# A recommendation tower on one core: a second row tile fetched row by row on SyncE, its list loaded first, the top weights' transfers one group of rows later

## The chip, the cores and the metric

The kernel runs on 1 core of one Trainium2 chip. The metric is the device time of one execution in microseconds (us); lower is better. Engines in the profile are PE (TensorE), PEld (TensorE's weight loads), DVE (VectorE), ACT (ScalarE), POOL (GpSimd) and SP (SyncE); SPq and ACTq are the instructions with which SP and ACT issue transfers.

## The reference, cut to what matters

For 512 samples, 26 embedding rows of 64 numbers each are looked up, projected and layer-normed, mixed over the 26 tables into 32 channels, layer-normed again, and joined by a projected dense input; the products of all pairs of the 33 vectors go through a linear layer with a layer norm and then, with the dense input, through a top network of three layers.

```python
e = jnp.stack([tbl_0[ids[:, 0]], tbl_1[ids[:, 1]], ..., tbl_25[ids[:, 25]]], axis=1)

x = layer_norm(dense_t @ Wd.T, gd, bd)
y = layer_norm(jnp.einsum('bnd,ed->bne', sparse_t, Ws), gs, bs)
y = jnp.einsum('bne,pn->bep', y, Wsi)
y = layer_norm(y, gsi, bsi)
y = jnp.swapaxes(y, 1, 2)
T = jnp.concatenate([x[:, None, :], y], axis=1)
Z = jnp.einsum('bnd,bmd->bnm', T, T)
Zflat = Z[:, TRIL_I, TRIL_J]
out = layer_norm(Zflat @ Wl.T, gl, bl)

h = jnp.concatenate([z, r_dense_t], axis=1)
h = jnp.maximum(h @ W_top1 + b_top1, 0.0)
h = jnp.maximum(h @ W_top2 + b_top2, 0.0)
y = h @ W_top3
```

## The kernel before, in words

The 26 tables are joined into one, `tables`; an id plus the first row of its table is the row to fetch. The 512 samples go in 8 chunks of 64. A chunk's 64 x 26 = 1664 rows of 64 numbers (256 bytes) are 13 row tiles of 128 rows, one row in each SBUF partition: `emb[:, chunk, tile, :]`. A chunk has four steps of 16 samples, and `GROUP` says which of its tiles a step takes: 0 to 3, 4 to 7, 8 and 9, 10 to 12. So there are 32 steps, numbered 0 to 31 here; step 31 takes tiles 10, 11 and 12 of chunk 7.

**Who fetches.** GpSimd (L298 to L310) issues one indirect transfer per row tile, in the order chunk, tile; each adds 16 to a semaphore of the chunk and its step (`gath`). The list for it, `idx`, is added up by VectorE in two parts: chunk 0 (L343), then chunks 1 to 7 (L346), for which GpSimd waits ahead of chunk 1. `LONE` names the chunks whose last tile, tile 12, is not fetched in this way. Of these SyncE loads 32 row numbers at a time into registers (L273, a `TENSOR_LOAD` from `lone_idx`, a list in one partition that VectorE adds up at L349) and issues 32 transfers of one row each (L277), each preceded by a small register instruction. Before, `LONE` is chunk 4 alone, so 103 indirect transfers and 128 single rows in four groups.

**SyncE's queue.** It is written out by hand and runs in order: the first ids, the other ids, the list for the single rows, 11 more loads of weights and constants (L255 to L265), the wait for `lone_idx`, 32 rows, the wait for step 0's turned rows, the weights `wl` (L284, 1280 KB), 32 rows, the wait for step 5's turned rows (`et_t` at 6), the six transfers of the top network's weights (L287 to L292), the remaining 64 rows (L293), and the output (L295) when everything is done. The top weights are first needed by ScalarE's `affine` (L721), which waits for all six.

**Who waits for rows.** TensorE's queue is in order too. In slot n it runs `turn_rows(n)` (L857, it transposes the rows of step n), then parts of the linear layer and the top network of earlier blocks of 128 samples (L957 and L961 are the linear layer of a block, L938 and L947 turn its features), `products(n-4)` (L926), and `by_gram(n)` (L868); ahead of `turn_rows(n)` stand `to_channels(n-3)` (L900) and `mix_rows(n-2)` (L886). `turn_rows` waits for the step's gathers and, if the step takes a single-row tile, for all 128 rows of it:

```python
pe.wait_ge(gath[c][w], 16 * (GROUP[w][1] - GROUP[w][0] - lone))
if lone:
    pe.wait_ge(lone_in[LONE.index(c)], 16 * P)
```

Everything that TensorE does later stands behind that wait, and so do ScalarE (it copies what was turned, L657) and VectorE. Behind step 31 come the last block's linear layer and top network: L979, L996, L1008, L1029, L1039, L1047, L1056.

Before the first step TensorE, ScalarE and VectorE prepare the weights: VectorE's first instructions are four fills, the sums of the lists, then `centre` of the weights (L323, L324); TensorE multiplies the dense input (L1065).

Of the kernel before, what the change touches and what calls it, by code (L numbers as in the profile page):

```python
# [9 lines left out]
ALU = mybir.AluOpType  # L10
# [3 lines left out]
P = 128  # L14
# [28 lines left out]
NQ = 4  # L43
NT = NQ + 1

LONE = (4,)
SOME = 32
ROWS = sum(VOCAB)

# [41 lines left out]
def tower(nc, tables, ids, lone_ids, consts, hot, wst, wsi_rows, gs, bs, pair_shifts, wlt,  # L91
          dense_t, wdt, gd, bd, gl, bl, w1, b1, w2, b2, w3, out):
    ctx = ExitStack()
    with ctx:  # L94
        def sb(name, shape, dt=F32):
            return ctx.enter_context(nc.sbuf_tensor(name, shape, dt))

        def sem(name):
            return ctx.enter_context(nc.semaphore(name))

        ids_sb = sb("ids_sb", [P, 2 * NC * TILES], U32)
        idx = sb("idx", [P, NC * TILES], U32)
        lone_sb = sb("lone_sb", [1, 2 * P * len(LONE)], U32)
        lone_idx = sb("lone_idx", [1, P * len(LONE)], U32)
        const_sb = sb("const_sb", [P, P + TILES * TOUCH])
# [104 lines left out]
        ld_lone, lone_ok = sem("ld_lone"), sem("lone_ok")  # L210
        lone_in = [sem(f"lone_in{c}") for c in LONE]
        idx_ok, wc_ok, mix_ok, row_ok, fill_ok, m_ok, wg_ok, bits_ok = [
# [37 lines left out]
        @block.sync  # L250
        def _(sp):
            sp.dma_start(ids_sb[:, 0:2 * TILES], ids[:, 0:2 * TILES]).then_inc(ld_first, 16)
            sp.dma_start(ids_sb[:, 2 * TILES:], ids[:, 2 * TILES:]).then_inc(ld_ids, 16)
            sp.dma_start(lone_sb[:, :], lone_ids).then_inc(ld_lone, 16)
            sp.dma_start(wsi_sb[:, :, :], wsi_rows).then_inc(ld_wsi, 16)  # L255
            sp.dma_start(dn[:, :, :], dense_t).then_inc(ld_x, 16)
            sp.dma_start(wd_sb[:, :, :], wdt).then_inc(ld_x, 16)
            sp.dma_start(bs_sb[:, :], bs).then_inc(ld_ws, 16)
            sp.dma_start(gs_sb[:, :], gs.broadcast_to([P, E])).then_inc(ld_ws, 16)
            sp.dma_start(w1_sb[:, 3:5, :], w1[:, 3:5, :]).then_inc(ld_dense, 16)  # L260
            sp.dma_start(b1_c, b1).then_inc(ld_dense, 16)
            sp.dma_start(gd_c, gd).then_inc(ld_vec, 16)
            sp.dma_start(bd_c, bd).then_inc(ld_vec, 16)
            sp.dma_start(pp_sb[:, :, :], pair_shifts).then_inc(ld_pp, 16)
            sp.dma_start(hot_sb[:, :, :, :], hot).then_inc(ld_pp, 16)  # L265

            def fetch_rows(times):

                for _ in range(times):
                    at = SOME * fetched[0]  # L270
                    i, r = divmod(at, P)
                    fetched[0] += 1
                    _, rows = nc.values_load_multi_w_load_instructions(  # L273
                        lone_idx[0:1, at:at + SOME], engines=[mybir.EngineType.SP], min_val=0, max_val=ROWS - 1,
                        skip_runtime_bounds_check_because="an id is that of a row of its table")
                    for j, row in enumerate(rows):
                        sp.dma_start(emb[r + j:r + j + 1, LONE[i], TILES - 1, :],  # L277
                                     tables[bass.DynSlice(row, 1), :]).then_inc(lone_in[i], 16)

            fetched = [0]  # L280
            sp.wait_ge(lone_ok, 1)
            fetch_rows(1)
            sp.wait_ge(et_t, 1)
            sp.dma_start(wl_sb[:, :, :], wlt).then_inc(ld_wl, 16)  # L284
            fetch_rows(1)
            sp.wait_ge(et_t, 6)
            sp.dma_start(gl_c, gl).then_inc(ld_top, 16)  # L287
            sp.dma_start(bl_c, bl).then_inc(ld_top, 16)
            sp.dma_start(b2_c, b2).then_inc(ld_top, 16)
            sp.dma_start(w3_c, w3).then_inc(ld_top, 16)  # L290
            sp.dma_start(w1_sb[:, 0:3, :], w1[:, 0:3, :]).then_inc(ld_top, 16)
            sp.dma_start(w2_sb[:, :, :], w2).then_inc(ld_top, 16)  # L292
            fetch_rows(P * len(LONE) // SOME - fetched[0])  # L293
            sp.wait_ge(y_ok, NK)
            sp.dma_start(out, y_sb[:, :]).then_inc(out_ok, 16)  # L295
            sp.wait_ge(out_ok, 16)

        @block.gpsimd  # L298
        def _(pool):
            pool.wait_ge(idx_ok, 1)  # L300
            for c in range(NC):
                if c == 1:
                    pool.wait_ge(idx_ok, 2)
                for w, (t0, t1) in enumerate(GROUP):
                    for t in range(t0, t1 - (w == NW - 1 and c in LONE)):
                        at = c * TILES + t
# [6 lines left out]
        def _(dve):  # L313
# [14 lines left out]
            def build_mix(w):  # L328

                t0, t1 = GROUP[w]  # L330
                if w == 0:
# [10 lines left out]
            dve.wait_ge(ld_first, 16)  # L342
            nc.vector.tensor_tensor(idx[:, 0:TILES], ids_sb[:, 0:TILES], ids_sb[:, TILES:2 * TILES], ALU.add).then_inc(idx_ok, 1)  # L343

            dve.wait_ge(ld_ids, 16)
            nc.vector.tensor_tensor(idx[:, TILES:], ids_sb[:, 2 * TILES:(NC + 1) * TILES],  # L346
                                    ids_sb[:, (NC + 1) * TILES:], ALU.add).then_inc(idx_ok, 1)
            dve.wait_ge(ld_lone, 16)
            nc.vector.tensor_tensor(lone_idx[:, :], lone_sb[:, 0:P * len(LONE)], lone_sb[:, P * len(LONE):],  # L349
                                    ALU.add).then_inc(lone_ok, 1)  # L350
            dve.wait_ge(ld_wst, 16)
            centre(wc[:, :], wst_sb[:, :], sums[:, 0:1], [P, E], E)
            nc.vector.nop().then_inc(wc_ok, 1)
# [470 lines left out]
        def _(pe):  # L824
# [23 lines left out]
            def turn_rows(m):  # L848
                c, w = divmod(m, NW)
                lone = w == NW - 1 and c in LONE  # L850
# [3 lines that stand above are left out]
                if m:  # L854
                    pe.wait_ge(qe_done, m)
                for i, (t, _) in enumerate(pairs(w)):
                    last = nc.tensor.transpose(  # L857
                        etp[:, i, :], emb[:, c, t:t + 2, :].rearrange("p t d -> p (t d)"), ident)
                last.then_inc(et_t, 1)
# [415 lines left out]
```

## Time and profile before

| what | value |
|---|---|
| median of 3 runs | 168.81 us (168.36 to 170.68) |
| the profiled execution | 168.31 us |
| its span (first to last recorded instruction) | 166.5 us |
| busy share of the span | PE 92%, PEld 71%, DVE 68%, ACT 60%, POOL 59% |
| mean granted TensorE clock | 0.979 of full speed |
| single-row transfers on SyncE / indirect transfers on GpSimd | 128 / 103 |

The profiled execution spends 1.8 us outside its span. A share is busy time over the span; a busy PE is not PE at its peak, and POOL's and SP's own issuing work is partly not counted as busy. Times in the trace are counted from the start of the span.

### The profile page before, as it was taken

Reading aid. Unit: us, or ns where it says so; the run is one execution under the profiler, and the core shown is the slowest. Engines: PE = TensorE matmul, PEld = TensorE weight load, DVE = VectorE, ACT = ScalarE, POOL = GpSimd, SP = SyncE. Lnnn points to the kernel's source line nnn. Section 1 sums busy time; section 2 is a strip of 40 time slices with the busy share of each in tenths; the row PEclk is TensorE's granted clock in tenths of the full one; section 3 lists DMA queues with packets and bytes.
Section 4 is the critical chain, followed back from the end, with each engine's and each line's share of the span. In section 5 each row is a group of like instructions: output and inputs, shape, how many; then the busy total and the mean of one; then the engine's idle time right before and its main releaser. Section 6 shows DMA issues by size and latency. Waiting matters only on the chain.

```text
span 166.5 us, 5662 instructions
## 1 busy us (share of the span) xinstructions
PE 152.7 (92%) x2155; PEld 118.0 (71%) x2155; DVE 112.4 (68%) x319; ACT 100.1 (60%) x292; POOL 98.3 (59%) x107
## 2 busy tenths in 40 slices
PE   7398798898888997999999999999999899989994
PEld 6184454565567776877789888767998777779883
DVE  3627562657878979956975898569488766985520
ACT  3201335677878786765796689558767766653221
POOL 3777777777777777777777777777777600000000
PEclk9956999999999999999999999999999999999999
DMA  5831137111742111111111111111111100000000
GB/s 126 290 98 26 26 68 308 25 32 33 203 167 31 29 24 37 29 24 34 25 28 29 34 28 24 31 28 28 32 28 24 35 0 4 2 6 4 0 0 0
DMA packets 6609, 8.32 MB, mean 50 GB/s; under 512 B 3395, under 2 KB 4293, under 8 KB 6454
## 3 DMA queue, kind: packets, MB, share of 16 engines
q0 software_dynamic: 3296, 3.38, 10.3%
q1 hardware_dynamic: 2998, 4.41, 8.4%
q8 instruction: 17, 0.28, 0.7%
q10 hardware_dynamic: 288, 0.17, 0.4%
q14 instruction: 10, 0.08, 0.1%
HBM read 7.95 MB, written 0.00 MB: 48 GB/s over the span
## 4 chain that ended last, share of the span: by engine, by line
POOL 56%; issue 18%; PE 17%; DMA 3%; DVE 1%; ACT 1%; POOLq 1%
POOL emb L307 56%; DMA emb<-in_tables,idx 2%; PE ps L957 2%; PE ps L1019 2%; PE ps L1029 2%; PE ps L979 2%; PE ps L886 1%; PE ps L900 1%; PE ps L1039 1%; DMA ids_sb<-in_ids 1%; PE ps L1047 1%; PE ps L926 1%; PE ps L1008 1%; POOLq L94 1%; PE ps L1056 1%
## 5 line engine op out<-in xcount | busy, mean ns | idle before, releaser
L307 POOL DMA_INDIRECT emb<-in_tables,idx x103 | 98.1, 952 | 33.7 <-issue 31.1
L673 ACT ACTIVATE vsq<-ps 128x512 f32<-128x512 f32 x32 | 19.2, 599 | 14.3 <-PE ps L900 13.9
L886 PE MATMUL ps<-mix,es 128*64 128x64 f32 (+5 forms) x320 | 25.3, 280 | 0.0
L886 PEld LDWEIGHTS ps<-mix,es 128*64 128x64 f32 x320 | 19.9, 136 | 5.3 <-DVE es L435 0.8
L868 PE MATMUL ps<-gram,et 128*128 128x128 f32 (+1 forms) x112 | 20.6, 300 | 3.1 <-ACT et L657 2.7
L900 PE MATMUL ps<-u,wg 64*128 64x128 f32 x256 | 22.9, 297 | 0.2
L900 PEld LDWEIGHTS ps<-u,wg 64*128 64x128 f32 x256 | 16.8, 186 | 7.5 <-issue 5.0
L451 DVE TENSOR_TENSOR T<-ps,r 128x512 f32<-128x512 f32 x32 | 21.8, 680 | 0.1
L441 DVE TENSOR_REDUCE ss<-vsq 128x16 f32<-128x512 f32 x32 | 21.1, 659 | 0.0
L632 ACT ACTIVATE ps<-shift 128x512 f32<-128x512 f32 x32 | 19.2, 600 | 0.0
L868 PEld LDWEIGHTS ps<-gram,et 128*128 128x128 f32 x112 | 14.9, 190 | 5.5 <-ACT et L657 4.5
L926 PEld LDWEIGHTS ps<-T 128*32 128x32 f32 x1024 | 12.2, 110 | 9.3 <-issue 8.7
L417 DVE TENSOR_TENSOR qe<-ps,emb 128x256 f32<-128x256 f32 (+2 forms) x32 | 11.7, 366 | 10.5 <-PE ps L868 10.4
L685 ACT ACTIVATE zs<-ps 128x136 f32<-128x136 f32 x32 | 9.1, 283 | 13.9 <-PE ps L926 13.8
L926 PE MATMUL ps<-T 128*32 128x34 f32 x1024 | 15.2, 198 | 2.2 <-issue 2.2
L857 PE MATMUL ps<-const_sb,emb 128*128 128x128 f32 x56 | 12.9, 300 | 0.8 <-DMA emb<-in_tables,idx 0.5
L657 ACT ACTIVATE et<-ps 128x256 f32<-128x256 f32 x32 | 12.2, 381 | 2.4 <-PE ps L857 2.4
L667 ACT ACTIVATE u<-ps 128x256 f32<-128x256 f32 x32 | 12.0, 376 | 0.1
L435 DVE TENSOR_TENSOR es<-emb,rstd 128x256 f32<-128x256 f32 (+2 forms) x32 | 11.5, 361 | 0.0
L429 DVE RECIPROCAL rstd<-std 128x4 f32<-128x4 f32 (+2 forms) x32 | 5.4, 169 | 7.7 <-ACT std L662 6.8
L423 DVE TENSOR_REDUCE var<-qe 128x4 f32<-128x256 f32 (+2 forms) x32 | 10.5, 329 | 0.1
L662 ACT ACTIVATE std<-var,eps 128x4 f32<-128x4 f32 (+2 forms) x32 | 9.3, 291 | 1.2 <-DVE var L423 1.1
(137 smaller groups left out, 220.0 us busy)
## 6 DMA issues: line engine op xcount, KB each, us to landing
emb<-in_tables SPq DMA_DIRECT2D x128, 0.2 KB
emb<-in_tables,idx POOLq DMA_INDIRECT x103, 2.4
wl_sb<-in_wlt SPq DMA_DIRECT2D x1, 1280.0 KB, 6.4
w_sb<-in_w SPq DMA_DIRECT2D x2, 512.0 KB, 4.8
w_sb<-in_w SPq DMA_DIRECT2D x1, 768.0 KB
dn<-in_dense_t SPq DMA_DIRECT2D x1, 512.0 KB, 3.8
wsi_sb<-in_wsi_rows SPq DMA_DIRECT2D x1, 208.0 KB, 3.3
hot_sb<-in_hot SPq DMA_DIRECT2D x1, 160.0 KB
```

The source lines that it names most:

```text
L307: nc.gpsimd.indirect_dma_start(emb[:, c, t, :], None, tables, bass.IndirectOffsetOnAxis(ap=idx[:, at:at + 1], axis=0),).then_inc(gath[c][w ...
L441: nc.vector.tensor_reduce(ss[:, m % 2, :], vsq[:, m % 2, :].rearrange("p (s q) -> p s q", s=WIN), AX.X, ALU.add).then_inc(ss_ok, 1)
L451: nc.vector.tensor_tensor(T[:, c % 2, WIN * w:WIN * (w + 1), 2:C].rearrange("p (h s) q -> p h s q", h=2), vp[m % 2].rearrange("p h (s q) - ...
L632: nc.scalar.activation(vp[m % 2].rearrange("p h (s q) -> p h s q", s=HALF), shift[:, :].unsqueeze(1).unsqueeze(1).broadcast_to([P, 2, HALF ...
L657: nc.scalar.activation(et[:, m % 2, :, :], etp, ACT.Copy).then_inc(et_c, 1)
L667: nc.scalar.activation(u[:, m % 2, :], up, ACT.Copy).then_inc(u_copied, 1)
L673: nc.scalar.activation(vsq[:, m % 2, :].rearrange("p (h c) -> p h c", h=2), vp[m % 2], ACT.Square).then_inc(sq_ok, 1)
L857: last = nc.tensor.transpose(etp[:, i, :], emb[:, c, t:t + 2, :].rearrange("p t d -> p (t d)"), ident)
L868: last = nc.tensor.matmul(qp[:, at:at + 2 - lone, :], et[:, m % 2, i, :], gram[:, D * lone:], start=True, stop=True)
L886: last = nc.tensor.matmul(up[D * h:D * h + D, PROJ * s0:PROJ * (s0 + ns)], es[:, c % 2, t, :], mix[:, t, at:at + ns, :].rearrange("p b q - ...
L900: last = nc.tensor.matmul(vp[m % 2][:, h, at:at + HP // 2], wg[rows, :], u[rows, m % 2, at:at + HP // 2], start=False, stop=(at > 0), skip ...
L926: last = nc.tensor.matmul(gp[32 * j:32 * j + 32, C * g:C * (g + 1)], T[:, c % 2, s, 2:C], T[:, c % 2, s, :], start=True, stop=True)
```

## The change

Chunk 7 joins `LONE`. Its tile 12, the last row tile of the program, is then no longer fetched by GpSimd but by SyncE as 128 single rows, after the 128 of chunk 4. The list for single rows is twice as long; its load goes ahead of the load of the other ids, and VectorE adds it up ahead of the list for chunks 1 to 7. Behind `wl` two groups of rows go out in place of one, so the top weights' transfers come one group later. The last call, `fetch_rows(P * len(LONE) // SOME - fetched[0])`, is unchanged in its text and now issues five groups in place of two.

```diff
-LONE = (4,)
+LONE = (4, 7)
@@ sync
             sp.dma_start(ids_sb[:, 0:2 * TILES], ids[:, 0:2 * TILES]).then_inc(ld_first, 16)
+            sp.dma_start(lone_sb[:, :], lone_ids).then_inc(ld_lone, 16)
             sp.dma_start(ids_sb[:, 2 * TILES:], ids[:, 2 * TILES:]).then_inc(ld_ids, 16)
-            sp.dma_start(lone_sb[:, :], lone_ids).then_inc(ld_lone, 16)
@@ sync
             fetch_rows(1)
             sp.wait_ge(et_t, 1)
             sp.dma_start(wl_sb[:, :, :], wlt).then_inc(ld_wl, 16)
-            fetch_rows(1)
+            fetch_rows(2)
             sp.wait_ge(et_t, 6)
@@ vector
             nc.vector.tensor_tensor(idx[:, 0:TILES], ids_sb[:, 0:TILES], ids_sb[:, TILES:2 * TILES], ALU.add).then_inc(idx_ok, 1)
 
+            dve.wait_ge(ld_lone, 16)
+            nc.vector.tensor_tensor(lone_idx[:, :], lone_sb[:, 0:P * len(LONE)], lone_sb[:, P * len(LONE):],
+                                    ALU.add).then_inc(lone_ok, 1)
             dve.wait_ge(ld_ids, 16)
             nc.vector.tensor_tensor(idx[:, TILES:], ids_sb[:, 2 * TILES:(NC + 1) * TILES],
                                     ids_sb[:, (NC + 1) * TILES:], ALU.add).then_inc(idx_ok, 1)
-            dve.wait_ge(ld_lone, 16)
-            nc.vector.tensor_tensor(lone_idx[:, :], lone_sb[:, 0:P * len(LONE)], lone_sb[:, P * len(LONE):],
-                                    ALU.add).then_inc(lone_ok, 1)
```

On SyncE's queue, first at its start, in the difference of the two programs (- before, + changed; `lone_sb` takes the list for single rows):

```order
 L250 UNCONDITIONAL_BRANCH
 L252 DMA ids_sb<-in_ids 128x26
-L253 DMA ids_sb<-in_ids 128x182
-L254 DMA lone_sb<-in_lone_ids 1x256
+L253 DMA lone_sb<-in_lone_ids 1x512
+L254 DMA ids_sb<-in_ids 128x182
 L255 DMA wsi_sb<-in_wsi_rows 128x416
 L256 DMA dn<-in_dense_t 128x1024
```

The two loads change places, and the list's has twice the length.

Then on the same queue, behind the second group of rows (`L277 ISA` is the register instruction of a row, `L277 DMA` its transfer):

```order
 L277 ISA
 L277 DMA emb<-in_tables 1x64
+L273 TENSOR_LOAD lone_idx
+L277 ISA
+L277 DMA emb<-in_tables 1x64
```

Here one register load and 32 such pairs are new ahead of the top weights' first transfer (L287); behind the old end of the rows, right ahead of the output's transfer, three more loads and 96 pairs are new. In all SyncE has 544 rows in place of 284.

On VectorE, near its start:

```order
 L341 MEMSET T 128x128
 L343 ISA idx<-ids_sb 128x26
-L346 ISA idx<-ids_sb 128x182
-L349 ISA lone_idx<-lone_sb 1x256
+L346 ISA lone_idx<-lone_sb 1x512
+L349 ISA idx<-ids_sb 128x182
 L323 TENSOR_REDUCE sums<-wst_sb 128x1
 L324 SCALAR_TENSOR_TENSOR wc<-sums,wst_sb 128x128
```

The two sums change places. TensorE's and ScalarE's rows are the same in both programs, and GpSimd has 102 indirect transfers in place of 103.

## Rows read from the trace of the kernel before

**Rows 1.** The page: busy time, share of the span and instructions of each engine.
```profile
PE 152.7 (92%) x2155; PEld 118.0 (71%) x2155; DVE 112.4 (68%) x319; ACT 100.1 (60%) x292; POOL 98.3 (59%) x107
```
**Rows 2.** The page: the chain that ended last, its shares by engine.
```profile
POOL 56%; issue 18%; PE 17%; DMA 3%; DVE 1%; ACT 1%; POOLq 1%
```
**Rows 3.** The chain in order of time: start us, us, what.
```profile
126.23 0.94 POOL emb L307
127.48 3.74 DMA emb<-in_tables,idx
...
133.79 0.76 PE ps L886 x8
134.55 0.37 PE ps L857 x2
...
164.01 0.61 PE ps L1056 x4
```
**Rows 4.** Timeline of PE at steps 30 and 31: start us, us, what.
```profile
131.27 0.33 PE L857 MATMUL ps<-const_sb,emb 128*128 128x128 f32 x1 [0.53 <-DMA emb<-in_tables,idx]
...
134.48 0.44 PE L857 MATMUL ps<-const_sb,emb 128*128 128x128 f32 x2
```
**Rows 5.** POOL's last transfer in its timeline, and all 103 by line.
```profile
131.24 0.94 POOL L307 DMA_INDIRECT emb<-in_tables,idx  x1 [0.30 <-issue]
...
DMA to landing us min/median/max: 2.3/2.4/3.9
```
**Rows 6.** Timeline of SP's queue: start us, us, what; neighbours of one line merged.
```profile
9.31 13.48 SPq L277 DMA_DIRECT2D emb<-in_tables  x32
...
25.48 13.39 SPq L277 DMA_DIRECT2D emb<-in_tables  x32
...
40.31 1.57 SPq L290 DMA_DIRECT2D vec<-in_w  x1
...
42.40 0.52 SPq L292 DMA_DIRECT2D w_sb<-in_w  x1
45.19 28.77 SPq L277 DMA_DIRECT2D emb<-in_tables  x64
```
**Rows 7.** SP's queue at the fourth and at the last row group's ends; its register loads; all its rows.
```profile
60.65 0.68 SPq L277 DMA_DIRECT2D emb<-in_tables  x2
...
73.73 0.23 SPq L277 DMA_DIRECT2D emb<-in_tables  x1
...
L273 SPq TENSOR_LOAD <-lone_idx x4: 2054/2062/2169, 7.0 to 58.3; - x4
...
L277 SPq DMA_DIRECT2D emb<-in_tables x128: 224/228/304, 9.3 to 73.7; - x128
```
**Rows 8.** Landing: the output (issue, SP's wait), the first ids (issue to landing).
```profile
164.94 0.24 SPq L295 DMA_DIRECT2D out<-y_sb  x1
...
SPq L94 <- DMA out<-y_sb: 0.9, 1, 0.9
...
ids_sb<-in_ids SPq DMA_DIRECT2D x1, 13.0 KB, 1.8
```
**Rows 9.** DVE's timeline at the start; POOL and PE at step 12; ACT L721.
```profile
3.69 0.27 DVE L349 CUSTOM_DVE_ANT_0 lone_idx<-lone_sb 1x256 uint16<-1x256 uint16 x1
...
56.02 0.94 POOL L307 DMA_INDIRECT emb<-in_tables,idx  x1 [0.30 <-issue]
...
61.54 0.44 PE L857 MATMUL ps<-const_sb,emb 128*128 128x128 f32 x2
...
L721 ACT ACTIVATE zn<-ps,vec x10: 448/462/482, 84.7 to 158.3; 128x128 f32<-128x128 f32 x10
```
**Rows 10.** Stretches with PE alone: stretch, length, PE busy, granted clock, DMA share, GB/s.
```profile
5.93:8.40 2.47, 0.00 (x1) 1.00 0.84 270
8.40:15.40 7.00, 6.72 (x23) 0.51 0.28 66
15.40:20.00 4.60, 3.04 (x14) 1.00 0.15 30
```

## The prediction

> **What bounds the kernel now.** I read the page's busy shares first, then the chain that ended last, then the queues of PE, POOL and SP around the last steps. PE is busy 92% of the span, POOL only 59% [rows 1], yet the chain runs through POOL for 56% of the span and through its issue gaps for another 18% [rows 2]. Both are true, since the two are nearly in balance. POOL issues a gather every 1.25 us (126.23 to 127.48 in the chain [rows 3]), and PE, which starts its steps late behind the preparation, catches up with it only near the end: the gather issued at 127.48, the last that step 30 needs, ends a wait of PE's at 131.27, and that wait is only 0.53 us [rows 3, 4]. From there on the chain is PE's: step 31's rows are turned at 134.5, right behind L886 and with no wait, and the linear layer (L957) stands next in the queue [rows 3, 4]. So the end is set by PE's queue from 131.27 on, and the last gather, issued at 131.24 and landed some 2.4 us later at 133.6 [rows 5], is 0.9 us early for its use at 134.5.
>
> **What the removed gather is worth: nothing.** It is the 103rd, behind the gather of 127.48 that still ends step 30's wait. POOL is done 1.25 us earlier, but nothing waits for that. If step 31 had been waiting for it unseen, the gain could reach at most PE's whole distance between the two turns less its own work, and since the chain shows L886 ending where L857 begins [rows 3], I take 0.
>
> **What SP's new rows cost.** This is the term that decides. A group on SP is one register load of 2.06 us [rows 7] and 32 transfers. The third group's first transfer is at 45.19 and the fourth's at 60.65 [rows 6, 7], so a group takes 15.46 us. (Check: the two groups together last 28.77, and 28.77 - 15.46 = 13.31 for the 32 rows of the fourth; the first group's 32 took 13.48 and the second's 13.39 [rows 6].) Before, SP is never kept waiting ahead of its rows: each piece of its queue follows the one before within its own issue time, so its whole order can be laid out by adding. Moving the top weights one group later exchanges two pieces of that sum and leaves the fourth group's last transfer where it was, at 73.73 [rows 7]. Chunk 4's rows are thus no later than before, and its step 19 did not wait for them. Chunk 7 adds four groups behind them: 73.73 + 4 x 15.46 = 135.57 for the issue of the last row. PE wants that row at 134.48. The queue is late before any landing is counted.
>
> The landing of a single row is not shown by itself. Its nearest row is the output, one partition and 2 KB: issued at 164.94, 0.24 us of issue and 0.9 us of wait, 1.14 us [rows 8]. The far end is the first ids, 128 partitions, 1.8 us [rows 8]. I take 1.2 us, near the output's. The last row is then in at 136.8, and PE waits 136.8 - 134.5 = 2.3 us at L857 of step 31.
>
> The Trainium skill, page "DMA: Bandwidth & Descriptors", section "Anatomy of one DMA", puts a fixed cost of about 2.0 us on each transfer, most of it the receipt of the write, on GpSimd's path. By that figure the wait would be 3.1 us instead of 2.3 and the total 171.4 instead of 170.6; the output's 1.14 us speaks against taking it for one row on SP's path.
>
> **How much of the wait reaches the end.** Queued behind the waiting instruction on PE are L957, L926 and L868 of the same slot and then the whole tail up to 164.01 [rows 3]. ScalarE's copy of the turned rows and VectorE's work of step 31 hang on it as well. PE has no other work to do meanwhile, since its queue is in order. Behind 134.55 the chain is PE nearly throughout, so there is no slack in which to get the wait back. All 2.3 us count. The same reasoning shields the estimate from the small edits: the end is now set by SP's clock, 135.57 plus landing, and what PE loses before 134.5 only shortens its wait.
>
> **The other edits, with one answer.** The longer list costs VectorE 0.27 us or up to twice that, and the ids' load goes one issue later, so the sum for chunks 1 to 7 and the weights' `centre`, which stands right behind 3.69 + 0.27 now [rows 9], end some 0.2 to 0.5 us later. That can move PE's first steps by as much; the cover is PE's 0.53 us wait at 131.27 [rows 4] and, now, the wait at step 31 behind it. POOL needs the second sum only ahead of its 14th gather, at some 3.0 + 13 x 1.25 = 19 us. If the cover were gone it would cost at most 0.5. The top weights go out 15.46 us later: the last is issued at 57.9 in place of 42.4 [rows 6], while their first use is at 84.7 [rows 9]. Their bytes now run beside the gathers of 54 to 63 us. There PE turns step 12 at 61.54, whose last gather was issued at 56.02 and was in at some 58.4 [rows 5, 9]: 3.1 us of cover. I take 0; the other end is a shift of step 12 that the waits above take in again.
>
> **Sum.** Against the profiled execution: 168.31 + 0 (gather) + 2.3 (step 31) + 0 (edits) = 170.6. The median of the runs is 0.5 above the profiled one, so the forecast is 168.81 + 2.3 = 171.1. Its own bounds: landing 1.14 to 1.8 gives 2.2 to 2.9; groups at the first one's pace add 4 x (13.48 - 13.31) = 0.7, giving 3.6; and if the 1.57 us for L290 [rows 6] does not come back (its neighbours take some 0.4), everything behind is 1.15 earlier, giving 1.1. So 169.9 to 172.4. A difference within 2% of this kernel, 3.4 us, is about what a measurement can't tell from no change.
>
> **Rival 1: the pause costs PE its clock.** In the preparation PE stood for 2.47 us (5.93 to 8.40) at the full grant; then the grant fell to 0.51, 1.2 GHz, for the 7.0 us to 15.40, though PE was busy 6.72 of these, and was back at 2.4 GHz behind that [rows 10]. The new pause at step 31 is 2.3 us, of the same length, and what follows is the densest part of the program. If it happens again, work of up to 7 us runs at half speed: 3.5 us at most, and I take 2.4 since a shorter cold stretch is possible. Time: 171.1 + 2.4 = 173.5 (172.3 to 175). Against it: this is one event in one trace, and that fall came when short work with a further gap of 0.3 us stood around it; here the work before the pause and behind it is dense.
>
> The Trainium skill, page "TensorE: Matmul & The Clock Gate", Part 1, says that the throttled clock is the default, that only activity releases it and an idle array falls back. By that rule alone an array idle for long enough is slow again, which is this rival; that the grant did fall behind 2.47 us here agrees with it.
>
> **Rival 2, on the other side: the rows are in time and the time stays.** The mechanism is SP's pace. It takes effect if the four added groups are shorter by 2.3 us together, that is 18 ns of the 0.42 us a row; or half of it from L290's stall going and the other half from the pace. For it: the fourth group (13.31) was in fact faster than the first (13.48), as less other traffic ran beside it. Against it: a row's issue has a median of 228 ns and a least of 224 [rows 7], so there is no such reserve in the transfers. Past the point where the last row is in by 134.5 nothing more is gained, because PE is not waiting there: 168.3 to 168.9, not slower. A gain would need the wait at 131.27 to shrink too, 0.5 at most.
>
> **Rival 3: SP falls further behind.** 128 more single transfers follow without the break that the top weights gave, and L290's 1.57 us shows that the issue can be held up [rows 6]. Held up once more per group by 1.15, the wait is 2.3 + 4.6 = 6.9: 175.7. Against it: the 64 rows from 45.19 on show no such hold.
>
> **How the numbers follow.** Forecast, rows late and clock kept: 0.51. Rival 1: 0.33. Rival 2: 0.10. Rival 3: 0.04. Another 0.02 is for an unforeseen gain. Slower by over 2% (172.2): nearly all of rival 1, 0.31, rival 3, 0.04, and 0.04 from the upper edge of the forecast, together 0.39; faster by over 2% 0.02; the remainder within 2% 0.59. The range 169.6 to 174.3 holds the forecast's own range and most of rival 1, and leaves out rival 2, the top of rival 1 and rival 3.
>
> **What would show it.** In the changed profile: SP's last row issued at 135.6, the fourth group's at 73.7; PE idle at L857 of step 31 for some 2.3 us, released by a row of `emb`; POOL's last gather at about 130.0; PE's wait at step 30 unchanged within 0.5; the top weights' last issue at 57.9 with no wait at L721. Rival 1 is right if the granted clock falls under 1 behind step 31. The prediction is wrong if L857 of step 31 does not wait, if it waits but the end moves by less, or if a wait appears at step 19 or in the preparation that lasts to the end.

## The result and the profile after

The changed kernel takes 170.12 us in the median of 20 runs (169.54 to 174.08), the kernel before 168.06 us (167.58 to 170.68): ratio 1.0112, 95% interval 1.0088 to 1.0135, slower by 1.1%. The interval leaves out 1, so a change well under 2% could be told from none here, which the prediction had doubted. The execution whose profile follows took 172.54 us, above that median, because in some executions TensorE's granted clock falls behind the new pause; the ratios leave most of those executions out, and the medians and ranges of runs don't.

The ends of the rows that set the time, first in the timeline of TensorE (start us, us, what, idle time before it and its releaser):

```profile
131.18 0.33 PE L857 MATMUL ps<-const_sb,emb 128*128 128x128 f32 x1
...
133.62 0.83 PE L886 MATMUL ps<-mix,es 128*64 128x128 f32 x10
137.48 0.66 PE L857 MATMUL ps<-const_sb,emb 128*128 128x128 f32 x2 [3.03 <-issue]
137.79 2.06 PE L957 MATMUL ps<-wlm_hi,zf_hi 128*128 128x512 f32 x4
139.64 1.39 PE L957 MATMUL ps<-wlm_lo,zf_hi 128*128 128x512 f32 x4
140.96 0.46 PE L926 MATMUL ps<-T 128*32 128x34 f32 x32
```

Step 30 starts as it did, at 131.18 against 131.27 [rows 4], but its wait of 0.53 us is gone. Step 31 starts at 137.48, 3.0 us later than at 134.48 [rows 4], and ahead of it stands one wait of 3.03 us. Its releaser is given as "issue", since the profile does not follow a single row's semaphore; what released it must be read from SyncE's queue:

```profile
5.08 1.49 SPq L262 DMA_DIRECT2D vec<-in_gd  x1
...
10.31 13.48 SPq L277 DMA_DIRECT2D emb<-in_tables  x32
23.84 0.37 SPq L284 DMA_DIRECT2D wl_sb<-in_wlt  x1
26.48 28.67 SPq L277 DMA_DIRECT2D emb<-in_tables  x64
55.20 0.37 SPq L287 DMA_DIRECT2D vec<-in_gl  x1
...
56.56 0.43 SPq L290 DMA_DIRECT2D vec<-in_w  x1
...
57.51 1.30 SPq L292 DMA_DIRECT2D w_sb<-in_w  x1
61.08 75.37 SPq L277 DMA_DIRECT2D emb<-in_tables  x160
```

The rows run to 61.08 + 75.37 = 136.45, so the last is issued at 136.45 - 0.23 = 136.22, and step 31 starts 1.26 us after that. Compared with [rows 6], the first row is 1.0 us later, behind a hold at L262 (1.49 us in place of some 0.43), the hold at L290 (1.57 us) is gone and one at L292 (1.30 us) has come. The five groups from 61.08 on take (75.37 - 13.3) / 4 = 15.5 us each, as computed.

The granted clock, in stretches of the trace around the new pause (stretch, length, PE busy, PEclk, DMA share, GB/s):

```profile
136.00:137.00 1.00, 0.00 (x0) 0.94 0.00 1
137.00:138.00 1.00, 0.52 (x3) 0.50 0.00 0
138.00:139.00 1.00, 1.00 (x4) 0.50 0.00 0
139.00:140.00 1.00, 1.00 (x3) 0.50 0.00 0
140.00:141.00 1.00, 1.00 (x8) 0.85 0.00 0
```

It fell from 2.4 to 1.2 GHz late in the pause and came back during the linear layer: from L857 to L926 of this slot the trace has 140.96 - 137.48 = 3.48 us, before 136.72 - 134.48 = 2.24, so the fall cost 1.24 us in this execution.

VectorE's timeline at the start, beside [rows 9]:

```profile
2.72 0.41 DVE L346 CUSTOM_DVE_ANT_0 lone_idx<-lone_sb 1x512 uint16<-1x512 uint16 x1
4.31 0.25 DVE L349 CUSTOM_DVE_ANT_0 idx<-ids_sb 128x182 uint16<-128x182 uint16 x1 [1.18 <-DMA ids_sb<-in_ids]
4.48 0.28 DVE L323 TENSOR_REDUCE sums<-wst_sb 128x1 f32<-128x128 f32 x1
```

GpSimd's 102nd gather in the kernel before; in the changed kernel the last one that step 30 needs, then all of its indirect transfers by line (ns least/median/most, first and last start), beside [rows 5]:

```profile
130.00 0.94 POOL L307 DMA_INDIRECT emb<-in_tables,idx  x1 [0.30 <-issue]
```

```profile
128.00 0.94 POOL L307 DMA_INDIRECT emb<-in_tables,idx  x1 [0.31 <-issue]
...
L307 POOL DMA_INDIRECT emb<-in_tables,idx x102: 940/944/1171, 3.1 to 130.5; - x102
```

ScalarE's `affine` by line, beside [rows 9]:

```profile
L721 ACT ACTIVATE zn<-ps,vec x10: 449/464/483, 85.2 to 162.5; 128x128 f32<-128x128 f32 x10
```

VectorE's last sum of the lists ends at 4.31 + 0.25 = 4.56 in place of 3.96, the first rows are turned at 17.88 in place of 17.30, and the top weights' first use is at 85.2 against 84.7 [rows 9]. GpSimd's last gather, the 102nd, starts at 130.5, 0.5 later than the 102nd of before at 130.0.

### The profile page after: what moved, and what is told of

Read it like the earlier page. It is cut to its first block, busy times and chain, and to the rows that moved or that the text cites. A ratio compares the mean times of both kernels' runs of the same rounds, so it can differ in the third digit from the quotient of the medians.

```text
span 170.7 us, 6049 instructions
## 1 busy us (share of the span) xinstructions
PE 153.4 (90%) x2155; PEld 118.8 (70%) x2155; DVE 112.5 (66%) x319; ACT 100.2 (59%) x292; POOL 97.8 (57%) x106
## 4 chain that ended last, share of the span: by engine, by line
PE 74%; ACT 11%; DVE 7%; issue 5%; DMA 2%; SPq 0%; DVEq 0%; ACTq 0%
PE ps L900 11%; PE ps L868 10%; PE ps L886 9%; PE ps L957 6%; PE ps L926 5%; PE ps L1019 5%; PE ps L857 4%; PE ps L1047 3%; PE ps L1084 3%; ACT vsq L673 3%; PE ps L1101 3%; PE ps L1065 2%; ACT et L657 2%; PE ps L1029 2%; PE ps L979 2%
## 5 line engine op out<-in xcount | busy, mean ns | idle before, releaser
L886 PE MATMUL ps<-mix,es 128*64 128x64 f32 (+5 forms) x320 | 25.3, 280 | 0.0
L886 PEld LDWEIGHTS ps<-mix,es 128*64 128x64 f32 x320 | 19.9, 136 | 5.3 <-DVE es L435 0.8
L900 PE MATMUL ps<-u,wg 64*128 64x128 f32 x256 | 22.9, 297 | 0.2
L900 PEld LDWEIGHTS ps<-u,wg 64*128 64x128 f32 x256 | 16.8, 186 | 7.5 <-issue 5.0
L926 PEld LDWEIGHTS ps<-T 128*32 128x32 f32 x1024 | 12.2, 110 | 9.3 <-issue 8.7
L685 ACT ACTIVATE zs<-ps 128x136 f32<-128x136 f32 x32 | 9.1, 285 | 15.5 <-PE ps L926 15.3
L926 PE MATMUL ps<-T 128*32 128x34 f32 x1024 | 15.2, 198 | 2.2 <-issue 2.1
L857 PE MATMUL ps<-const_sb,emb 128*128 128x128 f32 x56 | 13.1, 304 | 3.3 <-issue 3.0
L857 PEld LDWEIGHTS ps<-const_sb,emb 128*128 128x128 f32 x56 | 6.2, 142 | 5.9 <-issue 4.1
```

Of the source, the lines that this page charges most:

```text
L857: last = nc.tensor.transpose(etp[:, i, :], emb[:, c, t:t + 2, :].rearrange("p t d -> p (t d)"), ident)
L886: last = nc.tensor.matmul(up[D * h:D * h + D, PROJ * s0:PROJ * (s0 + ns)], es[:, c % 2, t, :], mix[:, t, at:at + ns, :].rearrange("p b q - ...
L900: last = nc.tensor.matmul(vp[m % 2][:, h, at:at + HP // 2], wg[rows, :], u[rows, m % 2, at:at + HP // 2], start=False, stop=(at > 0), skip ...
L926: last = nc.tensor.matmul(gp[32 * j:32 * j + 32, C * g:C * (g + 1)], T[:, c % 2, s, 2:C], T[:, c % 2, s, :], start=True, stop=True)
```

## The experiments

The theory at the start of this stage: the end is set by the arrival of SyncE's last row for step 31 and nothing else of the change; a fall of the granted clock comes on top in some executions. The rivals: the edits of order cost the time; the tail has slack; the removed gather is worth something that the late rows hide; the clock has no part. Every ratio below is to the kernel before as it ran beside that experiment: its medians were 168.62 us beside e1 to e4, 168.72 beside e5 to e8 and 168.02 beside e9 to e12.

### e1: the two edits of order alone

```diff
-LONE = (4, 7)
+LONE = (4,)
```

(against the changed kernel.)

> The two edits of order (list loaded and added up first, top weights one group of rows later) with chunk 4 alone fetched row by row. Theory (the end is set by SyncE's last row for step 31): nothing of the change's time comes from these edits, ratio to the kernel before 0.998 to 1.002. Rival (the later preparation or the moved top weights cost the time): ratio 1.008 to 1.012, and a later L857 in steps 30 and 31 in the trace.

Measured: ratio 0.9995 (0.9969 to 1.0021), median 168.55 us. The edits of order do not bring the change's time. VectorE's `centre` (L323) does start later with them, at 4.3 to 4.6 in the traces with the new order (e7 aside) against 3.9 to 4.1 with the old. What of that reaches PE is less clear: the first rows are turned at 17.43 to 17.93 with the new order and at 17.30 to 17.77 with the old. In e1 they are turned at 17.81, and PE still waits at step 30, as the line below shows. So its own lateness sets nothing there. Why the gather itself is in 0.7 us later than in the trace before is not shown; GpSimd's first gather starts at 3.04 in both.

```profile
131.94 0.33 PE L857 MATMUL ps<-const_sb,emb 128*128 128x128 f32 x1 [0.77 <-DMA emb<-in_tables,idx]
```

### e2: eight rows in one transfer

```diff
+                    if fetched[0] == P * len(LONE) // SOME:
+                        rows = rows[:SOME - 8]
+                        sp_last = sp.dma_start(emb[P - 8:P, LONE[i], TILES - 1, :],
+                                               tables[0:8, :]).then_inc(lone_in[i], 16)
                     for j, row in enumerate(rows):
...
-                    pe.wait_ge(lone_in[LONE.index(c)], 16 * P)
+                    pe.wait_ge(lone_in[LONE.index(c)], 16 * (P if c == 4 else P - 7))
```

> The changed kernel, but the last 8 rows of chunk 7's tile come in one transfer of 8 neighbouring rows of the table, so that part of the lookup is left out (partitions 120 to 127 hold other rows). SyncE issues 7 transfers fewer, 7 x 0.42 = 2.9 us, and its last row at 133.3 in place of 136.2. Theory: the wait at L857 of step 31 shrinks from 3.0 to 0.1 or less, no fall of the granted clock follows, ratio to before 0.998 to 1.002. Since the last gather stays removed, this also prices it: at nothing. Rival (the removed gather is worth up to 1.25 us once the rows are in time): 0.993 to 0.996. Rival (more single transfers slow the gathers or the engines): still over 1.005.

Measured: 1.0015 (0.9991 to 1.004), median 168.66 us. SyncE's last group ends at 122.20 + 9.97 = 132.17, and step 31 starts with no wait, right behind `mix_rows` (L886 in the original; this kernel's line numbers are 4 higher):

```profile
122.20 9.97 SPq L281 DMA_DIRECT2D emb<-in_tables  x24
```

```profile
130.72 0.33 PE L861 MATMUL ps<-const_sb,emb 128*128 128x128 f32 x1
...
133.16 0.83 PE L890 MATMUL ps<-mix,es 128*64 128x128 f32 x10
133.92 0.44 PE L861 MATMUL ps<-const_sb,emb 128*128 128x128 f32 x2
134.11 1.18 PE L961 MATMUL ps<-wlm_hi,zf_hi 128*128 128x512 f32 x4
```

With some 2.9 us taken from SyncE, the loss is gone. The gather is still removed and there is no gain, so the rival of a hidden gain falls too: 0.993 to 0.996 was expected of it, and the interval ends at 0.9991. And 248 single rows beside the gathers cost nothing that can be measured. This one trace has step 31 0.56 us earlier than the trace before, but the runs of the two kernels show no such difference.

### e4: eight rows more

```diff
+        extra = sb("extra", [8, D])
...
+                    if fetched[0] == P * len(LONE) // SOME:
+                        for j, row in enumerate(rows[:8]):
+                            sp.dma_start(extra[j:j + 1, :],
+                                         tables[bass.DynSlice(row, 1), :]).then_inc(lone_in[i], 16)
...
-                    pe.wait_ge(lone_in[LONE.index(c)], 16 * P)
+                    pe.wait_ge(lone_in[LONE.index(c)], 16 * (P if c == 4 else P + 8))
```

> The changed kernel with 8 more single rows, fetched into a tile of their own ahead of the last group and waited for with it: 8 x 0.42 = 3.4 us more on SyncE. Theory: every microsecond of SyncE's lateness reaches the end, so L857 of step 31 starts at about 140.9, and the median is 3.4 us above the changed kernel's without the clock's part (ratio to before about 1.031), up to 1.05 with it, since the longer pause of some 6.4 us makes the fall of the clock the rule. Rival (the tail has slack and only part of a wait counts): ratio under 1.022.

Measured: 1.0385 (1.0326 to 1.0444), median 175.45 us (173.68 to 175.95). In the trace SyncE's last group ends at 126.29 + 12.25 = 138.54, so its last row is issued at 138.31, and step 31 starts 1.25 us after that, behind a pause of 5.08 us:

```profile
122.74 3.46 SPq L279 DMA_DIRECT2D extra<-in_tables  x8
126.29 12.25 SPq L282 DMA_DIRECT2D emb<-in_tables  x32
```

```profile
139.56 0.66 PE L862 MATMUL ps<-const_sb,emb 128*128 128x128 f32 x2 [5.08 <-issue]
139.88 2.06 PE L962 MATMUL ps<-wlm_hi,zf_hi 128*128 128x512 f32 x4
141.73 1.91 PE L962 MATMUL ps<-wlm_lo,zf_hi 128*128 128x512 f32 x4
143.57 0.68 PE L931 MATMUL ps<-T 128*32 128x34 f32 x32
```

The start was expected at 140.9 and is 1.3 earlier: the 8 rows took 3.46 us, as computed, but the 32 behind them took 12.25 in place of 13.3, and the fourth group's first row went out at 60.62 in place of 61.08. Why that last group was quicker stays open. The rest is as expected: the tail has no slack, and the clock makes the loss larger than the lateness. L862 to L931 takes 4.01 us against 2.24, and the grant was 0.50 from 139 to 144.

### e3 and e8: the pause filled with dummy products

```diff
+                if m == N - 1:
+                    pe.wait_ge(qe_done, m)
                 if lone:
+                    if m == N - 1:
+                        for _ in range(10):
+                            nc.tensor.matmul(ps[:, 0, 0:E], wg[:, :], wg[:, :], start=True, stop=True)
                     pe.wait_ge(lone_in[LONE.index(c)], 16 * P)
```

(e8 has 4 in place of 10.)

> The changed kernel with 10 dummy products of TensorE (some 2.7 us at 2.4 GHz) ahead of the wait for step 31's single rows, into a bank that the step overwrites. Theory (two costs: the wait, and a fall of the granted clock behind it in some executions): the idle time at L857 nearly vanishes but step 31 starts as late as before the edit, at about 137.5 in the trace, the granted clock stays 1.00 behind it, and the runs lose their upper group (171.4 to 174.1), all lying at 169.5 to 170.5; ratio to before 1.009 to 1.013 with a smaller spread. Rival (the clock has no part in it): the same spread of runs as the changed kernel's, up to 174.

Measured for e3: 1.0137 (1.0096 to 1.0177), runs from 170.16 to 171.68 with a median of 170.45. No run comes near 174, which fits the two-cost theory, but the lowest is 0.6 above the changed kernel's lowest. The trace shows why:

```profile
59.23 75.38 SPq L277 DMA_DIRECT2D emb<-in_tables  x160
```

```profile
133.33 0.83 PE L891 MATMUL ps<-mix,es 128*64 128x128 f32 x10
134.09 2.50 PE L857 MATMUL ps<-wg 128*128 128x128 f32 x20
136.43 0.38 PE L862 MATMUL ps<-const_sb,emb 128*128 128x128 f32 x2
```

SyncE's rows ran to 59.23 + 75.38 = 134.61 here, with no hold at any small transfer. The last was issued at 134.38 and, by the 1.26 us of the other traces, in at 135.64. The dummies kept PE until 136.4, so they cost 0.8 in this execution.

> The changed kernel with 4 dummy products (1.0 us) in place of 10 ahead of the wait for the single rows of step 31. The 10 took 2.50 us and ended at 136.59, later than the rows of that execution can have come (134.38 + 1.25 = 135.6), so they had put some 0.8 us on it. Theory: with 4 the pause that is left is 0.2 us where the rows come at 135.6 and 1.2 us where they come at 136.6, the clock stays at 1.00, and the median is 169.5 to 170.0 with no run over 171. Rival (fillers cost by themselves): no better than the 10.

Measured for e8: 1.0133 (1.0096 to 1.0171), runs 169.78, 169.87, 170.4, 171.22, 171.22 and 171.4, no better than e3, and the expected bound of 171 does not hold. The run of 169.87 has a mean granted clock of 0.979, the other five have 1.0, so no fall of any length lies in them, and a group of runs at 171.2 to 171.4 exists without any fall of the clock. What is in them was not traced. The holds on SyncE, of 1 us each, are the one known thing of that size, and that they are in these runs is not shown.

### e5: the changed kernel again

> The changed kernel itself, for a trace of an execution near its median and as the measure for the three beside it. Theory: if SyncE's first row goes out at about 9.3 (no long hold at one of its small transfers, as in three of the five traces of this stage so far), its last row is issued at 134.4, step 31 starts at 134.4 + 1.25 = 135.6, and with the clock kept the time is 168.3 + 1.1 = 169.4 to 170.2; with a first row at 10.3 it is 1 us more, and where the granted clock falls behind the pause 1.2 to 2.5 us more again.

Measured: 1.0094 (1.0058 to 1.0129), runs 169.85, 169.88, 169.89, 169.98, 171.15 and 172.57. The lowest four lie in the band expected for no hold and a kept clock. The traced execution was the one of 172.57: first row at 9.83, a hold of 1.39 us at the last top weight, last row issued at 136.02, step 31 at 137.29 behind a pause of 3.03 us, and the grant at 0.50 from 138 to 140.

### e6, e9, e10: is the hold a matter of where the top weights go out?

e6 and e10 are `LONE = (4, 7)` alone; e9 has the top weights one group later as well.

> LONE = (4, 7) alone, with the order of the list's load, of VectorE's sums and of the top weights as before the change. Theory (SyncE's sum of issue times is the same in any order, and it does not wait for the list): the same time as the changed kernel, ratio to before 1.008 to 1.015. Rival (loading the list first or moving the top weights brings something back or costs something): a difference from the changed kernel of over 0.5%.

Measured for e6: 1.0168 (1.0119 to 1.0218), 171.06 us, 0.7% above e5. Its trace has a pause of 1.76 us, no fall of the clock, and a hold of 1.37 us at L290, where the kernel before had one [rows 6]. SyncE's queue and TensorE's at step 31:

```profile
40.50 1.37 SPq L290 DMA_DIRECT2D vec<-in_w  x1
...
45.11 90.83 SPq L277 DMA_DIRECT2D emb<-in_tables  x192
```

```profile
136.97 0.41 PE L857 MATMUL ps<-const_sb,emb 128*128 128x128 f32 x2 [1.76 <-issue]
137.14 1.18 PE L957 MATMUL ps<-wlm_hi,zf_hi 128*128 128x512 f32 x4
```

That made a new theory: at 39 us the small transfers are held, at 54 us less often.

> LONE = (4, 7) and the top weights one group later, but the list loaded and added up in the old order. It stands beside e10, which has the top weights in their old place as well; e6 had been 0.7% over the changed kernel and its trace had a hold of 0.9 us at L290, as before the change. Theory (the hold comes where the top weights go out at 39 us and less often at 54 us): like the changed kernel, ratio to before 1.007 to 1.013, and 0.3 to 0.8% under e10. Rival (e6's difference was chance, or came of the list's order): no difference between e9 and e10.

> LONE = (4, 7) alone, as e6, on the same chip as e9. Theory: ratio to before 1.012 to 1.018, a hold of about 1 us at L290 in the trace and the last row issued later by that than without it. Rival (chance): 1.008 to 1.011.

Measured: e9 1.0139 (1.0063 to 1.0214), e10 1.0133 (1.0071 to 1.0194). e9 was expected 0.3 to 0.8% under e10 and is not: four of its six runs are over 172 us and its median is 172.85, against 170.77. Its ratio rests on the other two. e10's trace has no hold at any of the top weights although they go out from 39.6 us on, while e9's has one of 1.47 us at L292. So the place does not decide whether a hold comes. Whether it makes one more likely stays open: the traces have a hold in three of four where the top weights go out at about 40 us, and in four of nine where they go out at about 55. e10 repeats e6 and comes out 0.35% lower, so e6's 0.7% over the changed kernel is within what repeats differ by. e10's trace also has the shortest pause, 0.96 us, with its grant kept:

```profile
44.67 90.79 SPq L278 DMA_DIRECT2D emb<-in_tables  x192
```

```profile
136.49 0.41 PE L858 MATMUL ps<-const_sb,emb 128*128 128x128 f32 x2 [0.96 <-issue]
```

### e11: chunk 7's tile alone on SyncE

```diff
-LONE = (4,)
+LONE = (7,)
```

> LONE = (7,): SyncE fetches chunk 7's tile 12 alone and is done at 74 us, GpSimd fetches chunk 4's again. GpSimd has 103 gathers as before the change, but the one removed stands behind those of step 30 and the one added ahead of them. Theory (a gather counts where it stands ahead of step 30's, and the last one does not): PE's wait at L857 of step 30 grows by one gather, 1.25 us, from about 0.5 to 1.8, step 31 follows 1.25 later, ratio to before 1.006 to 1.008. Rival (the number of gathers alone counts): 1.000, and with it a gain in the changed kernel that its late rows would hide.

Measured: 1.0085 (1.0049 to 1.0121). Step 31 starts at 135.60, 1.1 after that of before, and PE waits for gathers in three places instead of one, 1.4 us in all, the largest at step 29:

```profile
129.26 0.44 PE L857 MATMUL ps<-const_sb,emb 128*128 128x128 f32 x2 [0.56 <-DMA emb<-in_tables,idx]
...
132.40 0.33 PE L857 MATMUL ps<-const_sb,emb 128*128 128x128 f32 x1
...
135.60 0.44 PE L857 MATMUL ps<-const_sb,emb 128*128 128x128 f32 x2
```

The waits are spread over steps, not at step 30 alone as expected, and their sum is 0.9 us above the 0.53 of before, where one gather is 1.25. With the number of gathers unchanged at 103, one moved from behind step 30's to ahead of them costs 0.85%: a gather counts by where it stands.

### e7 and e12: SyncE's rows started earlier

e7 issues L261 to L265 on ScalarE. e12 adds to that `wl` and the six top weights on ScalarE, one a step, and takes tile 9 of chunk 7 for SyncE in place of tile 12.

```diff
             act.dma_start(const_sb[:, :], consts).then_inc(ld_const, 16)
+            act.dma_start(b1_c, b1).then_inc(ld_dense, 16)
+            act.dma_start(gd_c, gd).then_inc(ld_vec, 16)
...
```

> The changed kernel, but five small loads (L261 to L265, 2.4 us of SyncE's issue) go out on ScalarE behind its two. Theory: SyncE's rows start 2.4 us earlier, at about 6.9, the last row is issued at some 132.0 and in at 133.3, before PE wants it (134.5): no wait at step 31, no fall of the clock, ratio to before 0.997 to 1.002 and to the changed kernel 0.986 to 0.992. Rival (the pause is not due to SyncE's issue but to other load of the queues): the wait stays. Rival (ScalarE's part of the preparation is delayed to the end): steps later by 0.5 or more and the end with them.

Measured for e7: 1.0039 (1.0016 to 1.0063) with a median of 169.27 us, runs within 168.62 to 169.53. SyncE's first row goes out at 7.27 and its last group ends at 57.99 + 75.39 = 133.38; step 31 has no wait:

```profile
132.01 0.33 PE L857 MATMUL ps<-const_sb,emb 128*128 128x128 f32 x1
...
135.21 0.44 PE L857 MATMUL ps<-const_sb,emb 128*128 128x128 f32 x2
```

The wait is gone, and the time is not all back: 0.4% stays. In the trace PE has no wait at steps 30 and 31 and is 0.7 late at both. Its first turned rows are at 18.73 in place of 17.30, as in the expected rival of a later preparation. ScalarE's own work, which that rival had named, is not what delays it: VectorE waits until 5.60 for the ids' load, where it waited until 4.31 in the changed kernel. That the moved loads are the cause is not shown, since e12 moves the same five and has 4.36 and 17.76. The cause of the 0.4% stays open.

> A version that tries to be faster than both: chunk 7's single-row tile is tile 9, which step 30 takes, in place of tile 12; the five small loads are on ScalarE as in e7, and so are wl and the six top weights, one a step; SyncE issues only rows from 7.3 us on. Theory: its last row is issued at some 129.1 and in at 130.4, ahead of step 30 (130.8); GpSimd's last gather of step 30 is the one at 126.2, and PE's wait there (0.5 to 0.9 us) goes: ratio to before 0.994 to 0.998. Rival (ScalarE's 12 issues of 0.4 us stand in PE's way, or the rows are still late): 1.000 or more, with waits of PE at L868 for ScalarE's copies, or at step 30 for the rows.

Measured for e12: 1.0048 (1.0018 to 1.0078), not faster than before. Its rows end at 6.92 + 122.00 = 128.92 and are in at some 129.9, and the wait at step 30 is gone, as meant. But PE reaches step 30 at 131.63, 0.4 later than the wait let it before. On the way it waits 0.4 us in all for ScalarE at L899 (`to_channels`, L900 in the original), a wait that no other trace has, and 0.3 us for a gather of an earlier step; the first rows are turned at 17.76. So the expected rival holds in its result, and the 0.4 us fits its reason, ScalarE's added issues in PE's way; that they are the cause is argued, not shown. Taking away the gather's wait gave nothing.

## Why the prediction was right

**The wait at step 31** was the term that decides, and it is what the change costs: e2 removes it and the cost goes, e4 lengthens it and the cost grows. The sum of issue times on SyncE gave 135.57 for the last row. Six traces have a wait at step 31 (us; "PE ready" is the start less the pause):

| trace | last row issued | PE ready | step 31 starts | pause | start to end of span |
|---|---|---|---|---|---|
| changed | 136.22 | 134.45 | 137.48 | 3.03 | 33.2 |
| e5 | 136.02 | 134.26 | 137.29 | 3.03 | 33.5 |
| e9 | 136.27 | 134.67 | 137.53 | 2.86 | 34.7 |
| e6 | 135.71 | 135.21 | 136.97 | 1.76 | 31.9 |
| e10 | 135.23 | 135.53 | 136.49 | 0.96 | 32.0 |
| e4 (8 rows more) | 138.31 | 134.48 | 139.56 | 5.08 | 34.3 |

In all six the start is 1.25 to 1.27 us behind the last issue, near the 1.2 that was taken from the output. The Trainium skill, page "DMA: Bandwidth & Descriptors", section "Anatomy of one DMA", gives a fixed cost of about 2.0 us on GpSimd's path. An estimate from that figure would put the start 0.7 later than these traces have it, so for one row on SyncE's path the measurement decides.

The pause varies for two reasons. SyncE's last issue moves by 1 us with the holds at its small transfers, and PE's arrival moves by 1.3. Only the first counts: in e10 PE is ready 1.1 later than in the changed kernel's trace, its pause is 2.1 shorter, and its start is only 1.0 earlier, which is what SyncE's queue gives. This is what the prediction said of the small edits, that PE's lateness only shortens its wait. The prediction had one hold, as the lower bound of its sum if L290's did not come back; they turned out to come and go at L262 and at the top weights, and that step was too simple.

**The size, 2.3 us, is in part luck.** It stands beside 2.06 between the medians and 1.9 by the ratio (0.0112 x 168.06). It was counted from one execution, in which a hold of 1.15 had made SyncE late and PE was ready at 134.48. Without a hold the last row goes out at 134.4 (e3), which is only some 1.2 us late against 134.48; and e2's trace has PE ready at 133.92. The two faults pull against each other. An estimate from the fastest runs, with 1.8 us outside the span and 32.0 from step 31 to its end, has step 31 at 167.58 - 33.8 = 133.8 before and at 169.54 - 33.8 = 135.7 after, a cost of 1.9 us.

**All of it reaches the end.** From the start of step 31 to the end of the span there are 32.0 us before (166.5 - 134.48), and 31.9 to 32.0 in the nine experiments' traces with the grant kept from step 31 on (e1 to e3, e6 to e8, e10 to e12). The tail has no slack.

**The clock** was the first rival, with a chance of 0.33 and a time of 172.3 to 175. It did not come true for the median, but it did for a part of the executions: 6 of the changed kernel's 20 runs are over 172 us, and the profiled execution, whose grant fell behind step 31, is one of them. In the traces the grant fell behind pauses of 2.86, 3.03, 3.03 and 5.08 us, and not behind 0.96 and 1.76; the tail was then 33.2 to 34.7 us, so the fall cost 1.2 to 2.7 where 2.4 was taken. The rule of the Trainium skill ("TensorE: Matmul & The Clock Gate", Part 1), that an array left idle falls back to the throttled clock and activity releases it, agrees with these traces. In e3 and e8, where the pause was filled, neither trace shows a fall and none of the 12 runs reaches 172 (the highest is 171.68).

Two things keep this short of complete. The pause in the preparation, from which the prediction drew this rival, stands in all fourteen traces, 2.2 to 2.5 us long, and the grant fell behind it in six of them only (before, e1, e3, e4, e5, e7). And in the kernel before, with no pause at step 31, single executions too are 2 us above the others (170.68 of 20 runs; 170.62 and 170.74 of 23, with a mean grant of 0.97); what happened in them was not traced.

**The removed gather is worth nothing**: shown by e2 and, from the other side, by e11. The prediction's own ground was thinner: it put the last gather's landing at the median of 2.4 us and so 0.9 early, although the gather of 127.48 had taken 3.74 [rows 3].

**The small edits** were put at 0 behind a cover of 0.53 us, PE's wait at step 30, and e1 measures them at nothing. In the profile after, PE reaches step 30 at 131.18; before, it was there at 131.27 - 0.53 = 130.74. So 0.4 of the cover was used, and the wait is gone also because the gather of 128.00 was in by 131.18, at most 3.2 us behind its start, where that of before took 3.74.

**Not slower** (the second rival) needed a pace of SyncE that no trace has: a group takes 15.5 us in all of them. **SP further behind** (the third) needed holds within the groups, and for the same reason there were none.

## What to carry to other kernels

Work that is given to an idle queue has a due time like any other: add up that queue's issue times from its first instruction to the last one needed, and compare with the moment of use, since a queue that has long been idle at the place can still be 2 us late once its work is doubled. A transfer or instruction saved counts by its place ahead of the wait that ends last, not by their number. And a pause that is cut into dense TensorE work can cost more than its length, in some executions only, so the spread of the runs is to be read as well as the median.

## What was not expected of the hardware

- SyncE's issue of a small transfer lasts 0.3 to 0.5 us in most places. In eight of the fourteen traces it was held at one or two of them for 1.20 to 1.84 us (L262 twice, and among the top weights L288, L289, L290 twice and L292 three times, by the original's lines); in the other six no small transfer took over 1 us. Where the hold comes varies between executions of nearly the same queue. Its cause stays open.
- A single-row transfer from SyncE was in, to TensorE's next start, 1.25 to 1.27 us after its issue began, in six traces. The gathers were done by then: from 136 to 137 in the changed kernel's trace the DMA engines' share is 0.00.
- The same start of SyncE's queue brought VectorE the ids' second load at 5.60 in e7 and at 4.36 in e12, and PE its first turned rows at 18.73 and 17.76. Why e7's trace was 1 us later was not found.
- A version of e12 with the list loaded in the old order, which might win the 0.4 us of preparation back, was not tried.
